# Negated row maxima carried as two extra contraction rows, and part of the finishing sums on TensorE

## The edit

The operands `kp` and `qm` of the shifted scores grow from 96 to 98 rows. `kp` holds 1.0 in rows 96 and 97; two transfers per sequence on SyncE's queue (`send_max`) write the high and low parts of the maxima into rows 96 and 97 of `qm`, from `mxT`, which is now a plain copy of 32x128. The selector and its matmul are gone. `spread_max` moves ahead by one step in a lap without a routing step and by a smaller one in a lap with it, and TensorE waits for the transfers (`max_landed`) ahead of the shifted scores of a sequence. SyncE's sequence of pair loads, masked loads and `send_max` is laid anew. At the end, groups 1, 4 and 7 are summed by matmuls with the identity into PSUM and copied out by ScalarE; VectorE blends the other five.

```diff
+def send_max(m, sp, s, rows, ready, shifted):
+    sp.wait_ge(ready, s + 1)
+    if s >= 4:
+        sp.wait_ge(shifted, HG * (s - 3))
+    to, half = m.qm[(s // 2) % 2], slice((s % 2) * P, (s % 2 + 1) * P)
+    for w in range(2):
+        sp.dma_start(to[MAX_ROW + w:MAX_ROW + w + 1, :, :, half].rearrange("o g j k -> o (g j) k").bitcast(F32),
+                     rows[HEADS * w:HEADS * (w + 1)].bitcast(F32)).then_inc(m.max_in[s % 2], 16)
+
+def max_landed(engine, m, s):
+    engine.wait_ge(m.max_in[s % 2], 32 * (s // 2 + 1))
...
             def _(sp):
-                for k in range(PAIRS):
+                sp.wait_ge(m.qk_out[1], 16)
+                load_pair(m, sp, 2, 2)
+                send_max(m, sp, 0, mxT[0], mxT_done, shifted)
+                for k in range(1, PAIRS):
                     ahead = k + 1
...
                         load_pair(m, sp, ahead, ahead % PAIR_BUFFERS)
+                    send_max(m, sp, 2 * k - 1, mxT[1], mxT_done, shifted)
                     if k >= 2:
                         sp.wait_ge(shifted, HG * 2 * (k - 1))
                         load_masked(m, sp, k)
+                    send_max(m, sp, 2 * k, mxT[0], mxT_done, shifted)
...
+                send_max(m, sp, SEQS - 1, mxT[1], mxT_done, shifted)
...
                 def spread_max(s):
                     dve.wait_ge(turned, s + 1)
-                    wait(dve, shifted, HG * (s - 1))
-                    nc.vector.tensor_tensor(mxT[s % 2][0:32], bc(psM[0:32, 0:P].unsqueeze(1), 32, 4, P),
-                                            bc(m.const[0:32, C_MASK:C_MASK + 4].unsqueeze(2), 32, 4, P),
-                                            ALU.mult).then_inc(mxT_done, 1)
+                    if s >= 2:
+                        max_landed(dve, m, s - 2)
+                    nc.vector.tensor_copy(mxT[s % 2][:], psM[0:32, 0:P]).then_inc(mxT_done, 1)
...
                     if inner:
                         divide(s - 2)
+                    if routing is None and s + 1 < SEQS:
+                        spread_max(s + 1)
...
                     if varying is not None:
                         post_variance(post, dve, varying)
+                    if routing is not None and s + 1 < SEQS:
+                        spread_max(s + 1)
                     if routing is not None:
                         choose_expert(r, dve, routing)
                     if placing is not None:
                         index_place(r, dve, placing, post.rank_out)
-                    if s + 1 < SEQS:
-                        spread_max(s + 1)
...
                     if g == 0:
...
-                        pe.wait_ge(mxT_done, s + 1)
+                        max_landed(pe, m, s)
                     wait(pe, exped, HG * s + g - 1)
                     nc.tensor.matmul(ps2[:, g % 2, :].rearrange("p (j k) -> p j k", j=4), kp[side(s)][:, g, tok(s)],
-                                     qm[(s // 2) % 2][:, g, :, tok(s)], start=True, stop=False)
-                    nc.tensor.matmul(ps2[:, g % 2, :], selr[:, g, :], mxT[s % 2][:].rearrange("p j k -> p (j k)"), start=False, stop=True
-                                     ).then_inc(shifted, 1)
+                                     qm[(s // 2) % 2][:, g, :, tok(s)], start=True, stop=True).then_inc(shifted, 1)
...
+BY_PE = (1, 4, 7)
...
+                def add(i, n, rows):
+                    return nc.tensor.matmul(psA[:, i, :], m.ident, rows[:, n * GT:(n + 1) * GT, :].rearrange("p s c -> p (s c)"),
+                                     start=(rows is m.X), stop=(rows is m.X3), skip_group_check=True)
+
+                for i, n in enumerate(BY_PE):
+                    add(i, n, m.X)
+                pe.wait_ge(lower, 2 * 16 * HALVES)
+                for i, n in enumerate(BY_PE):
+                    add(i, n, m.V)
+                    pe.wait_ge(upper[n * GT // HS1], 2 * 16)
+                    add(i, n, m.X3).then_inc(down, 1)
...
                 for n in range(GROUPS):
-                    act.wait_ge(m.blends[1], GROUPS + n + 1)
+                    if n in BY_PE:
+                        i = BY_PE.index(n)
+                        act.wait_ge(down, ETILES + i + 1)
+                        nc.scalar.activation(m.X[:, n * GT:(n + 1) * GT, :].rearrange("p s c -> p (s c)"), psA[:, i, :],
+                                             ACT.Copy).then_inc(weighed, 1)
+                        act.wait_ge(weighed, ETILES + i + 1)
+                    else:
+                        act.wait_ge(m.blends[1], GROUPS + BY_DVE.index(n) + 1)
```

More of the change, by code:

```diff
@@ L46 @@
 C_ONESB = C_TRI + P
-C_SEL = C_ONESB + P
-C_MASK = C_SEL + 4
+C_MASK = C_ONESB + P
 C_EXP = C_MASK + 4
@@ L71, in constants @@
         c[:, C_ONESB + 32 * j:C_ONESB + 32 * j + 32] = (col // 8 == j)[None, :]
-        c[:, C_SEL + j] = (p < 32) & (p % 8 // 2 == j)
         c[:, C_MASK + j] = (p % 32) // 8 == j
@@ L1121 @@
 PAIR_BUFFERS = 3
+MAX_ROW = 96
 PAIR_LOADS = 16 * 6
@@ L1231, in _ @@
                 for b in range(2):
-                    nc.gpsimd.memset(m.qm[b][:].bitcast(F32), 0.0).then_inc(m.zeroed, 1)
+                    nc.gpsimd.memset(m.qm[b][0:MAX_ROW].bitcast(F32), 0.0).then_inc(m.zeroed, 1)
                 pool.wait_ge(cleared, 2)
@@ L1576, in attention_loads @@
 def attention_loads(m, ctx):
-    m.qp, m.kp = ([m.sb(f"{x}{b}", [96, HG, PAIR], F32R, ctx) for b in range(PAIR_BUFFERS)]
-                  for x in ("qp", "kp"))
+    m.qp = [m.sb(f"qp{b}", [96, HG, PAIR], F32R, ctx) for b in range(PAIR_BUFFERS)]
+    m.kp = [m.sb(f"kp{b}", [MAX_ROW + 2, HG, PAIR], F32R, ctx) for b in range(PAIR_BUFFERS)]
     m.pair_in = m.sems(*(f"a_pair{b}" for b in range(PAIR_BUFFERS)))
-    m.qm = [m.sb(f"qm{b}", [96, HG, 4, PAIR], F32R, ctx) for b in range(2)]
+    m.qm = [m.sb(f"qm{b}", [MAX_ROW + 2, HG, 4, PAIR], F32R, ctx) for b in range(2)]
     m.qm_in = m.sems("a_qm_in0", "a_qm_in1")
+    m.max_in = m.sems("a_max_in0", "a_max_in1")
     m.qk_out = m.sems("p_qk_out0", "p_qk_out1")
@@ L1610, in attention @@
         two = lambda n, s, dt=F32: [m.sb(f"{n}{b}", s, dt, ctx) for b in range(2)]
-        selr = sb("selr", [P, HG, P], F32R)
         qp, kp, pair_in = m.qp, m.kp, m.pair_in
@@ L1616, in attention @@
         mneg = two("mneg", [P, HG, 4])
-        xm = two("xmx", [P, 4, HG, 2])
-        mxT = two("mxT", [P, 4, P], F32R)
+        xm = two("xmx", [P, 2, HG, 4])
+        mxT = two("mxT", [32, P], F32R)
         prob = [m.arena[:, b * HG * 4 * P:(b + 1) * HG * 4 * P].rearrange("p (g k) -> p g k", g=HG) for b in range(2)]
@@ L1624, in attention @@
         psO = m.ps("psAO", [P, 2, 512], ctx)
-        (cleared, made, km_pool, km_act, vb_done, scored, maxed, link, parted, turned, mxT_done, shifted,
+        cleared = m.zeroed
+        (made, km_pool, km_act, vb_done, scored, maxed, parted, turned, mxT_done, shifted,
          exped, mixed, divided, projected, kept) = m.sems(
-            "a_cleared", "a_made", "a_km_pool", "a_km_act", "a_vb", "a_scored", "a_maxed", "a_link", "a_parted",
+            "a_made", "a_km_pool", "a_km_act", "a_vb", "a_scored", "a_maxed", "a_parted",
             "a_turned", "a_mxT", "a_shifted", "a_exped", "a_mixed", "a_divided", "a_projected", "a_kept")
@@ L1644, in _ @@
             def _(sp):
-                for k in range(PAIRS):
+                sp.wait_ge(m.qk_out[1], 16)
+                load_pair(m, sp, 2, 2)
+                send_max(m, sp, 0, mxT[0], mxT_done, shifted)
+                for k in range(1, PAIRS):
                     ahead = k + 1
-                    if 2 <= ahead < PAIRS:
-                        if ahead >= PAIR_BUFFERS:
-                            sp.wait_ge(shifted, HG * 2 * (ahead - PAIR_BUFFERS + 1))
+                    if PAIR_BUFFERS <= ahead < PAIRS:
+                        sp.wait_ge(shifted, HG * 2 * (ahead - PAIR_BUFFERS + 1))
                         if ahead % 2 == 0:
@@ L1669, in mask_k @@
                     for j in range(KM_POOL):
-                        ins = nc.gpsimd.tensor_scalar(km[s % 2][:, :, j, :], kp[side(s)][:, :, tok(s)].bitcast(F32),
+                        ins = nc.gpsimd.tensor_scalar(km[s % 2][:, :, j, :], kp[side(s)][0:96, :, tok(s)].bitcast(F32),
                                                       mask(j), None, ALU.mult)
@@ L1677, in part_max @@
                     wait(pool, turned, s - 1)
[L1678 to L1681, removed]
+                    hi, lo = (xm[p][:, w] for w in range(2))
+                    mine = mneg[p][:]
+                    nc.gpsimd.tensor_copy(hi.bitcast(F32R), mine).then_inc(parted, 1)
+                    pool.wait_ge(parted, 2 * s + 1)
                     nc.gpsimd.tensor_tensor(lo, mine, hi, ALU.subtract).then_inc(parted, 1)
@@ L1694, in _ @@
                 mask_k(1)
-                for b in range(2):
-                    ins = nc.gpsimd.memset(mxT[b][:].rearrange("p j k -> p (j k)").bitcast(F32), 0.0)
-                ins.then_inc(cleared, 1)
                 part_max(0)
@@ L1732, in maximum @@
                     if g == 0:
```

(35 more changed lines are left out.)

## What the kernel has to compute

```python
# layer 1, after layer 0 (x: 32 sequences of 128 tokens, width 128; 16 heads of 8)
scores = einsum('bqhd,bkhd->bhqk', q, k) / sqrt(8)
attn   = softmax(scores, axis=-1)
o      = einsum('bhqk,bkhd->bqhd', attn, v).reshape(B, S, D)
x      = x + o @ w_o + b_o
# ... layer norm, router, top 2 of 8 experts ...
moe    = einsum('etd,te->td', out_e, ew)
out    = residual + x + moe        # the end of the kernel
```

## Baseline

| what | value |
|---|---|
| median of three runs | 704.39 us |
| the profiled execution's own time, and its span | 706.34 us, 704.5 us |
| busy: PE, VectorE, ScalarE, GpSimd | 590.6, 476.1, 387.0, 434.4 us |
| first and last of the 32 `spread_max` (L1741) start at | 314.7 and 510.0 us |
| 425 to 445 us: PE, VectorE, ScalarE, GpSimd busy, of 20 us | 18.76, 16.74, 14.88, 16.23 us |
| the same stretch: granted clock, DMA share | 1.00, 0.37 |
| 690 to 704.5 us: PE and VectorE busy, of 14.5 us; granted clock, DMA share | 0.46 and 10.23 us; 0.60, 0.90 |
| 400 to 500 us: ScalarE's exponential (L1833) waited for the selector matmul (L1896) | 22.7 us in 24 waits |

### Profiler output for the unedited kernel

One profiled execution on the slowest core, in us unless ns is written; L12 is line 12 of the kernel. 1 busy time (PEld: TensorE's weight loads), 2 busy tenths in 40 slices (PEclk: granted clock), 3 DMA queues, 4 the chain that ended last, 5 costly groups with the idle time before them and its releaser, 6 DMA issues.

```text
span 704.5 us, 17725 instructions
## 1 busy us (share of the span) xinstructions
PE 590.6 (84%) x5541; PEld 477.7 (68%) x5541; DVE 476.1 (68%) x1520; ACT 387.0 (55%) x838; POOL 434.4 (62%) x573
## 2 busy tenths in 40 slices
PE   4999951999999298769989999999962699999992
PEld 2566631998999266546757666766741599999991
DVE  3665551776677467756768788778845488878876
ACT  3544400665556068766767777777641365555550
POOL 2677760576667675544453877978767055666663
PEclk9999995999999579976999999999995699999996
DMA  7999996777677618662973354443113798888857
GB/s 222 243 198 270 276 274 138 211 203 197 199 222 224 218 42 246 212 188 55 244 199 87 92 136 112 119 130 91 47 35 89 222 299 254 255 246 251 248 191 264
DMA packets 106297, 131.21 MB, mean 186 GB/s; under 512 B 16272, under 2 KB 83888, under 8 KB 106096
## 3 DMA queue, kind: packets, MB, share of 16 engines
q1 hardware_dynamic: 92864, 109.40, 57.3%
q0 software_dynamic: 9088, 18.76, 8.1%
q10 hardware_dynamic: 4272, 2.14, 1.0%
HBM read 80.75 MB, written 49.50 MB: 185 GB/s over the span
## 4 chain that ended last, share of the span: by engine, by line
PE 30%; POOL 12%; issue 9%; DVE 2%; DMA 2%; SPq 1%; ACT 1%; DVEq 0%; POOLq 0%
PE psO L2054 10%; PE psA L939 8%; POOL late_rows L358 7%; PE ps L1884 2%; PE ps L1894 2%; PE ps L1896 2%; PE psAO L1914 2%; POOL vb L1690 2%; PE psAO L1923 2%; PE psT L889 1%; DMA kp<-qk_parts 1%; POOL X L1480 1%; POOL rstd L1473 1%; DVE X L2092 1%; SPq L1129 1%
## 5 line engine op out<-in xcount | busy, mean ns | idle before, releaser
L948 POOL DMA_INDIRECT expert_rows<-fo,to x78 | 85.1, 1092 | 63.1 <-DVE fo L2065 49.6
L1735 DVE TENSOR_REDUCE mneg<-ps 128x4 f32<-128x512 f32 x128 | 86.2, 676 | 44.7 <-PE ps L1884 43.3
L948 POOL DMA_INDIRECT expert_rows<-eo,to x78 | 75.1, 963 | 56.5 <-ACT eo L1094 33.8
L1833 ACT ACTIVATE arena<-ps 128x512 f32<-128x512 f32 x128 | 75.4, 589 | 51.7 <-PE ps L1896 50.8
L358 POOL DMA_INDIRECT dispatch_rows<-row,index x64 | 62.4, 976 | 34.8 <-issue 19.2
L921 DVE CAST xh<-psT 128x256 fp32r<-128x256 f32 x78 | 33.0, 423 | 70.2 <-PE psT L889 70.0
L358 POOL DMA_INDIRECT late_rows<-row,index x64 | 63.9, 998 | 19.8 <-issue 15.1
L939 PE MATMUL psA<-xh,wh 128*128 128x256 f32 (+1 forms) x234 | 73.9, 316 | 1.1 <-DVE xl L925 1.1
L1826 ACT ACTIVATE km<-kp,const 96x512 fp32r<-96x512 f32 x96 | 67.7, 712 | 5.0 <-DMA kp<-qk_parts 2.3
L1884 PE MATMUL ps<-km,qp 96*128 96x512 f32 x128 | 64.0, 506 | 4.8 <-ACT km L1826 3.6
L939 PE MATMUL psA<-xh,wl 128*128 128x256 f32 (+1 forms) x234 | 67.5, 288 | 0.0
(11 more groups left out here) (227 smaller groups left out, 1567.0 us busy)
## 6 DMA issues: line engine op xcount, KB each, us to landing
late_rows<-tail SPq DMA_DIRECT2D x17, 1040.0 KB, 19.1
wb<-in_W1b SPq DMA_DIRECT2D x29, 578.0 KB
w<-in_W SPq DMA_DIRECT2D x29, 304.0 KB
qk_parts<-qk SPq DMA_DIRECT2D x8, 1024.0 KB, 4.6
qp<-qk_parts SPq DMA_DIRECT2D x48, 128.0 KB, 2.6
kp<-qk_parts SPq DMA_DIRECT2D x48, 128.0 KB, 3.8
qm<-qk_parts SPq DMA_DIRECT2D x192, 32.0 KB
arena<-in_W1b SPq DMA_DIRECT2D x10, 578.0 KB
```

The source lines that it names most:

```text
L948: pool.indirect_dma_start(out=m.ybuf, out_offset=bass.IndirectOffsetOnAxis(ap=to[b][:, a:a + 1], axis=0), in_=out[b][:, a, :], in_offset=N ...
L1735: nc.vector.tensor_reduce(mneg[s % 2][:, g, :], ps1[:, g % 2, :].rearrange("p (j k) -> p j k", j=4), AX_X, ALU.max, negate=True).then_inc( ...
L1833: nc.scalar.activation(prob[s % 2][:, g, :], ps2[:, g % 2, :], ACT.Exp, scale=ATT_SCALE).then_inc(exped, 1)
```

## On the chip

Slower: a run takes 3.6% more time than it did.

The changed kernel takes 728.19 us (median of ten runs, 725.48 to 733.52), the kernel before 703.14 us in ten runs beside it: 1.0358 times the time before, 95% interval 1.0328 to 1.0388. It is slower by some 25 us. The profiled execution took 729.03 us, with a span of 727.2 us.

The account below looks back on a forecast made before the run. The prediction took TensorE to bound attention before the change and the maxima's transfer loop to set laps of about 5.9 us after it; 5 us saved in attention and about 1.7 us at the end gave 698 us, range 688 to 707.

Parts of the forecast that it names:

- a small gain in attention: Attention's 31 laps: some 0.2 us saved a lap on average, 5 us in all, as a transfer comes into the loop.
- TensorE sets the pace: Attention: TensorE is the bound, 18.76 of 20 us busy, while the exponentials and the maxima wait for its matmuls.
- its selector matmuls are worth 28 us: Attention: four selector matmuls fewer per lap save about 0.9 us a lap, 28 us in all if TensorE stayed the bound.
- the loop of transposition, copy, issue and landing: Attention lap: maxima to shifted scores about 3.9 us, another 2 us to the next transposition, about 5.9 us a lap.
- The prediction's own terms for the way there: Transposition 0.27 us, VectorE's turn and copy about 0.9, two issues of 0.4 each, landing 2 to 2.6: given as about 3.9.
- VectorE's sixteen additions set the end: Kernel's end: additions run without a wait; with ten left and TensorE's nine matmuls, the last store goes about 1.7 us sooner.
- The strongest way to the other side: Attention: landing takes 3 us or more behind masked loads, laps 6.6 us, about 711 us; slower had 0.15 in all.

## Afterwards

### Why the prediction was wrong

The prediction was 698 us, a small gain in attention and 1.7 us at the end. The measured time is 728.19 us, 1.0358 times the time before. The main cause: the maxima now travel by two small transfers inside the lap, TensorE stands still until they have landed, and the transfers stand in SyncE's list and on DMA engines that carry the loads too. A kernel that made every transfer but had TensorE wait for none of them (maxima not added, fills of `late_rows` on ScalarE's queue in both) took 704.2 us against 724.6 us with the wait: 20.4 us. With the low part of the maxima left out, one transfer per sequence in place of two, the ratio fell from 1.0358 to 1.0113.

- Predicted: TensorE sets the pace, and its selector matmuls are worth 28 us if it stays the bound. This step failed first: the ceiling was far too high. With no wait for the maxima and the masked loads issued as early as before, a steady lap took 5.85 us against 6.24 us, 0.39 less and not 0.9, and the whole kernel 0.9936 of the time before. The chain of that run, followed back from the end of a stretch of attention, is GpSimd's (the scatters of rows, the masking of `kp`, the spreading of V). It ran mostly through GpSimd in the kernel before too: from 378 to 509 us TensorE had 18% of the chain, and the selector matmuls 2.6%, some 3.4 us. So busy 18.8 of 20 us didn't make TensorE the one bound; GpSimd, busy 16.2 of the 20, held more of the path.
- Predicted: the loop of transposition, copy, issue and landing makes a lap of 5.9 us, 3.9 there and 2 back. In the steady laps this step turned the sign. The loop was the right one, but over the 21 laps behind the first ten it took 4.19 us there and 2.29 back, 6.48 in all, above the 6.24 us of before. The prediction's own terms for the way there make 4.0 to 4.6 us, not 3.9. That one lap came to 3.91 is luck: transposition and copy took 1.41 us for 1.2, the issues 1.14 for 0.8, and the scores started 1.34 us after the last issue, for a landing of 2 to 2.6. The way back held a wait that the trace before shows: from the scores at 436.82 to the next transposition at 440.59 are 3.77 us, of which TensorE waited 1.24 for GpSimd's splitting of the maxima:

```profile
440.59 0.29 PE L1902 MATMUL psM<-const,xmx 128*32 128x128 f32 x1 [1.24 <-POOL xmx L1682]
```

- What else is in SyncE's list was priced at nothing, and in the first ten laps this cost more than the loop. The twelve masked loads of a pair moved behind the maxima of the odd sequence ahead of it, so they too became late: with no wait for the maxima this order alone held the laps at 6.23 us, and putting the loads first again brought them to 5.85 us. And two fills of 2 MB each lie in the list in the first laps. The laps after them took 13.5 and 13.6 us, 12.1 us more over ten laps than before; with these fills moved to the first stage the same laps took 5.6 and 5.8 us, but attention started 11.3 us later than in another run on the same chip. It isn't mainly the order in the queue, for the fills issued on ScalarE's queue left laps of 12.1 and 11.3 us. Nor is it the maxima alone: with no wait for them there were still laps of 11.3 and 9.3 us, in which GpSimd waited 5.6 and 3.6 us for pair loads. Before the change one lap took 9.6 us, with 4.5 us of the same wait. Why the fills met one lap there and two after the change was not tested.
- Predicted: VectorE's sixteen additions set the end, and 1.7 us are to be had. Not seen. VectorE did get through its ten by 721.3 us, but the last ones, and TensorE's, waited for the fetched rows, and the stores landed in 3.8 us in place of 2.7. The DMA engines were 0.90 busy in the last 14.5 us before and after; the half of the change that acts there, put alone into the kernel before, gave 0.9992 (0.9964 to 1.0020), which doesn't exclude a gain of 0.24%.
- The strongest way to the other side was named: landings of 3 us or more behind the masked loads, laps of 6.6 us, 711 us. The steady laps came close to it, at 6.48 us. The two long laps weren't in it.

The Trainium skill, page "DMA: Bandwidth & Descriptors", section "Rules for kernel authors", says that many small transfers should be one large one, since below 64 KB one pays mostly overhead. This trace agrees: the 8 KB transfers occupied SyncE's queue for 0.51 and 0.59 us each, as long as a load of 128 KB (three in 1.5 us), and let the scores go 2.48 us after the first issue began (454.35 to 456.83). One of them fewer was worth some 17 us over 32 sequences by the ratios (1.0358 less 1.0113, of 703 us); in the traces attention became 10.6 us shorter.

### What to carry to other kernels

A matmul on a busy engine may be cheaper than a transfer that this engine must wait for: sum up the whole loop, there and back, with the way back as it is after a stall, and compare it with the lap as it stands. Before giving a transfer to a queue, read that queue's list: what stands ahead of it in every lap, what it pushes back, and which large transfers pass once. The busiest engine need not be the one that sets the pace: here TensorE was busy 94% and GpSimd 81%, and the chain of waits ran mostly through GpSimd. Follow that chain before pricing what an engine is to be spared.

### What the hardware showed that was not expected

- The matmuls behind a stall ran at a lower clock. In the stretch from 351.3 to 357.8 us TensorE executed nothing; in the 3.6 us after it the granted clock was 0.50, which is 1.2 GHz, and 0.95 in the 4.6 us after that (1.00 is 2.4 GHz). The same shifted scores took 0.80 us there and 0.39 us at full clock. Busy times by stretch (PE, PEld, VectorE, ScalarE, GpSimd, then the granted clock, the DMA share and GB/s):

```profile
351.30:357.80 6.50, 0.00 (x0) 0.00 (x0) 1.55 (x2) 0.00 (x0) 0.27 (x1) 0.79 0.87 179
357.80:361.40 3.60, 3.60 (x35) 2.33 (x36) 0.17 (x1) 1.21 (x2) 1.90 (x5) 0.50 0.21 49
361.40:366.00 4.60, 3.22 (x42) 2.06 (x40) 3.60 (x11) 2.78 (x5) 2.22 (x6) 0.95 0.12 36
```

- Issuing took longer while a fill was under way: three pair loads took 1.5 us to issue in an ordinary lap of the kernel after, and 3.94 us right behind the issues of a fill. With the fills on ScalarE's queue three such loads still took 4.16 us.
